# Attention stage of a four-layer graph kernel: clipping on GpSimd, counts by way of PSUM, unrolled code

### What is the reference?

```python
q = (embeds[rows] @ qW).reshape(e, HEADS, dh)
k = (embeds[cols] @ kW).reshape(e, HEADS, dh)
v = (embeds[cols] @ vW).reshape(e, HEADS, dh)
scores = jnp.clip(jnp.einsum('ehd,ehd->eh', q, k), -10.0, 10.0)
exp_s = jnp.exp(scores)
norms = jax.ops.segment_sum(exp_s, rows, num_segments=nvar)[rows]
w = exp_s / (norms + 1e-08)
res = jax.ops.segment_sum(w[:, :, None] * v, rows, num_segments=nvar).reshape(nvar, d)
return embeds + res
```

### What does the change do?

GpSimd gets the clipping on both sides for all four heads, in place in `ex`, one operation for each tile. ScalarE takes two plain exponents of two heads each, with no Relu. TensorE copies each tile's counts to PSUM by a matmul with an f16 identity (`exact`), with two buffers. VectorE multiplies the clipped exponents with the counts out of PSUM. PSUM is laid out anew: two tensors of two score banks, two accumulators, two count buffers. Scores go four tiles ahead, counts three. The loops over the query blocks are unrolled in full, on all engines. The sums of a block are copied out three tiles into the next block; the load of the next layer's table is issued by SyncE instead of GpSimd, and the maximum over that table is taken at tile 75 instead of 24.

```diff
+            exact = sb("exact", [P, P], F16)
...
+                pair_ps = [main.enter_context(nc.psum_tensor(f"score_pair{k}", [P, HP2, 512], F32)) for k in range(2)]
+                acc = main.enter_context(nc.psum_tensor("att_acc", [P, 2, 512], F32))
+                c_ps = [main.enter_context(nc.psum_tensor(f"count_copy{k}", [P, 512], F32)) for k in range(2)]
...
+                AHEAD, CAHEAD, OUT = 4, 3, 3
...
                     @block.gpsimd
+                        def clipped(n):
+                            e.wait_ge(s_ex[1], n + 1)
+                            ins = e.tensor_scalar(ex[n % UR][:], ex[n % UR][:], EXP_HIGH, EXP_LOW, ALU.min, ALU.max)
+                            ins.then_inc(s_clip, 1)
...
                     @block.tensor
+                        def counts(n):
+                            e.wait_ge(s_c[n % CR], 16 * (n // CR + 1))
+                            if n >= 2:
+                                e.wait_ge(s_pr, n - 1)
+                            e.matmul(c_ps[n % 2][:, 0:QC], exact[:], cring[:, n % CR, :], start=True, stop=True).then_inc(s_cc, 1)
...
+                        for n in range(1, TILES):
+                            if n + AHEAD < TILES:
+                                scores(n + AHEAD, 0)
+                            sums(n)
+                            if n + AHEAD < TILES:
+                                scores(n + AHEAD, 1)
+                            if n + CAHEAD < TILES:
+                                counts(n + CAHEAD)
...
                     @block.scalar
-                            e.activation(short[j % UR][:], first_ps[:, 0:QC], ACT.Relu, bias=ten[:],
-                                         scale=negs[:]).then_inc(s_short, 1)
-                            e.activation(ex[j % UR][:, 1:H, :], rest_ps[j % 2][:, :, 0:QC], ACT.Exp,
-                                         scale=poss[:]).then_inc(s_rest, 1)
-                            e.activation(ex[j % UR][:, 0, :], short[j % UR][:], ACT.Exp, bias=ten[:],
-                                         scale=-1.0).then_inc(s_ex, 1)
+                        for n in range(TILES):
+                            for k in range(2):
+                                e.wait_ge(s_sc[k], n + 1)
+                                if k == 0 and n >= UR:
+                                    e.wait_ge(s_pr, n - UR + 1)
+                                e.activation(ex[n % UR][:, k * HP2:(k + 1) * HP2, :], pair_ps[k][:, :, 0:QC], ACT.Exp,
+                                             scale=poss[:]).then_inc(s_ex[k], 1)
...
                     @block.vector
-                            e.tensor_scalar(ex[j % UR][:, 1:H, :], ex[j % UR][:, 1:H, :], EXP_HIGH, None,
-                                            ALU.min).then_inc(s_capped, 1)
...
-                            e.scalar_tensor_tensor(pr[j % UR][:], ex[j % UR][:], EXP_LOW,
-                                                   cring[:, j % CR, :].unsqueeze(1).to_broadcast([P, H, QC]),
-                                                   ALU.max, ALU.mult).then_inc(s_pr, 1)
+                        def masked(n):
+                            e.wait_ge(s_cc, n + 1)
+                            e.wait_ge(s_clip, n + 1)
+                            if n >= UR:
+                                e.wait_ge(s_pv, n - UR + 1)
+                            e.tensor_tensor(pr[n % UR][:], ex[n % UR][:],
+                                            c_ps[n % 2][:, 0:QC].unsqueeze(1).to_broadcast([P, H, QC]),
+                                            ALU.mult).then_inc(s_pr, 1)
```

More of the change, by code:

```diff
@@ L1127, in gnn_kernel, with load_counts @@
             s_c = [sem(f"l1_c{k}") for k in range(CR)]
-            def load_counts(e, b, j):
-                e.dma_start(cring[:, j % CR, :], c_dram[j, :, bass.ds(b * QC, QC)]).then_inc(s_c[j % CR], 16)
+            exact = sb("exact", [P, P], F16)
+            def load_counts(e, n):
+                b, j = divmod(n, NT)
+                e.dma_start(cring[:, n % CR, :], c_dram[j, :, b * QC:(b + 1) * QC]).then_inc(s_c[n % CR], 16)
             pj = ExitStack()
@@ L1169, in _ @@
                         e.memset(bmost[:], 0.0).then_inc(s_z, 1)
-                        e.wait_ge(s_z, 3)
+                        e.tensor_copy(exact[:], ident[:]).then_inc(s_z, 1)
+                        e.wait_ge(s_z, 4)
                     @block.sync
@@ L1174, in _ @@
                         e.dma_start(vw[:], a["vW"]).then_inc(s_vw, 16)
-                        for j in range(CR):
-                            load_counts(e, 0, j)
+                        for n in range(CR):
+                            load_counts(e, n)
                         store_piece(e, 0)
@@ L1230, in gnn_kernel @@
                 UR = 5
-                short = [sb(f"short{k}", [P, QC], F32) for k in range(UR)]
                 ex = [sb(f"ex{k}", [P, H, QC], F32) for k in range(UR)]
                 pr = [sb(f"pr{k}", [P, H, QC], F32) for k in range(UR)]
-                ten = sb("ten", [P, 1], F32)
                 poss = sb("poss", [P, 1], F32)
[L1236 to L1241, removed]
+                HP2 = H // 2
+                pair_ps = [main.enter_context(nc.psum_tensor(f"score_pair{k}", [P, HP2, 512], F32)) for k in range(2)]
+                acc = main.enter_context(nc.psum_tensor("att_acc", [P, 2, 512], F32))
+                c_ps = [main.enter_context(nc.psum_tensor(f"count_copy{k}", [P, 512], F32)) for k in range(2)]
+                s_sc = [sem(f"l1_score{k}") for k in range(2)]
+                s_ex = [sem(f"l1_ex{k}") for k in range(2)]
+                s_cc, s_clip, s_pr, s_pv, s_acc, s_poss, s_pad = (
+                    sem("l1_" + k) for k in ("cc", "clip", "pr", "pv", "acc", "poss", "pad"))
                 s_bd, s_bd_in = sem("l1_bd"), sem("l1_bd_in")
-                AHEAD = 3
+                AHEAD, CAHEAD, OUT = 4, 3, 3
+                TILES = NQB * NT
+                RELATIONS_AT = NT + 2
+                LARGEST_AT = 3 * NT
                 with nc.Block() as block:
@@ L1246, in _ @@
                     def _(e):
+                        def clipped(n):
+                            e.wait_ge(s_ex[1], n + 1)
+                            ins = e.tensor_scalar(ex[n % UR][:], ex[n % UR][:], EXP_HIGH, EXP_LOW, ALU.min, ALU.max)
+                            ins.then_inc(s_clip, 1)
                         e.memset(xt[:, NQB * QC:], 1.0).then_inc(s_pad, 1)
                         e.wait_ge(s_pad, 1)
[L1249 to L1252, removed]
+                        for n in range(TILES):
+                            clipped(n)
+                            if n == NT:
+                                e.wait_ge(s_pieces[2], 64)
+                                e.memset(bd[:], 0.0).then_inc(s_pad, 1)
+                                e.wait_ge(s_pad, 2)
                         e.wait_ge(s_bd, 2)
@@ L1259, in _ @@
                         COPIES = {CR + 2: (2, 1), 14: (1, 0), 19: (2, 0)}
[L1260 to L1268, removed]
+                        for n in range(CR, TILES):
+                            if n in COPIES:
+                                load_copies(e, *COPIES[n])
+                            if n == RELATIONS_AT:
+                                e.wait_ge(s_pad, 2)
+                                load_relations(e, 0, s_bd_in)
+                            e.wait_ge(s_cc, n - CR + 1)
+                            load_counts(e, n)
@@ L1270, in _, with scores @@
                     @block.tensor
                     def _(e):
-                        def scores(b, j, first=False):
-                            if first and j in first_keys:
+                        def scores(n, k):
+                            b, j = divmod(n, NT)
+                            if k == 0 and b == 0 and j in first_keys:
                                 e.wait_ge(s_spread[1][first_keys.index(j)], SPREAD)
[L1275 to L1287, removed]
+                            if k == 0 and n == NT:
+                                for piece in (1, 2):
+                                    e.wait_ge(s_spread[0][piece], SPREAD)
+                            if n:
+                                e.wait_ge(s_ex[k], n)
+                            for h in range(HP2):
+                                mm = e.matmul(pair_ps[k][:, h, 0:QC], ka[0:D, k * HP2 + h, j * P:(j + 1) * P],
+                                              qa[0:D, k * HP2 + h, b * QC:(b + 1) * QC], start=True, stop=True)
@@ new lines, in scores, with sums @@
+                            mm.then_inc(s_sc[k], 1)
+                        def counts(n):
[3 more added lines that the diff above has]
+                            e.matmul(c_ps[n % 2][:, 0:QC], exact[:], cring[:, n % CR, :], start=True, stop=True).then_inc(s_cc, 1)
+                        def sums(n):
+                            b, j = divmod(n, NT)
+                            e.wait_ge(s_pr, n + 1)
+                            if j == 0 and b >= 2:
```

(80 more changed lines are left out.)

### Where does the old version spend its time?

How to read it: one execution, slowest core, us unless ns; L and a number is a source line. 1 busy time by engine, 2 the same in 40 slices (tenths; PEclk the granted TensorE clock), 3 DMA queues, 4 the chain that set the end, 5 groups by cost and what they waited for, 6 DMA issues and landing times. The chain is left out here.

```text
span 2467.5 us, 64202 instructions
## 1 busy us (share of the span) xinstructions
PE 2131.4 (86%) x22305; PEld 1792.1 (73%) x22306; DVE 1956.1 (79%) x2888; ACT 1285.4 (52%) x2996; POOL 591.3 (24%) x879
## 2 busy tenths in 40 slices
PE   2888887899999998776766666999999999999897
PEld 2777777899999998211111113799998599999787
DVE  8899998655565665899999996888887698888446
ACT  1888888333333332899999994432221622221323
POOL 3444443000000000200000001355554255555000
PEclk8999999899999999999999996999999999999799
DMA  2344444100010100511111113423233423232810
GB/s 67 147 165 170 167 168 160 69 29 28 28 41 29 41 15 14 140 47 41 42 42 41 42 41 129 138 73 85 73 86 64 181 72 86 72 86 45 299 43 21
DMA packets 94267, 205.36 MB, mean 83 GB/s; under 512 B 21204, under 2 KB 60756, under 8 KB 93952
## 3 DMA queue, kind: packets, MB, share of 16 engines
q1 hardware_dynamic: 80384, 182.39, 21.2%
q0 software_dynamic: 13696, 20.25, 4.3%
HBM read 116.99 MB, written 84.76 MB: 82 GB/s over the span
## 5 line engine op out<-in xcount | busy, mean ns | idle before, releaser
L1884 PE MATMUL l_bank<-tab,mask 128*128 128x192 f16 x7600 | 637.9, 247 | 7.3 <-PEq L1715 3.5
L1884 PEld LDWEIGHTS l_bank<-tab,mask 128*128 128x128 f16 x7600 | 630.9, 98 | 10.0 <-issue 9.3
L1470 DVE TENSOR_SCALAR mask<-code 128x1600 int32<-128x1600 int32 x304 | 543.7, 1815 | 95.8 <-PE l_bank L1884 70.6
L1860 POOL DMA_INDIRECT ggot<-table_dram,gidx x408 | 387.1, 949 | 265.4 <-PE l_bank L1884 204.9
L1351 DVE SCALAR_TENSOR_TENSOR pr<-ex,cring 128x1568 f32<-128x1568 f32 x200 | 356.3, 1782 | 0.0
L1289 PE MATMUL att_acc<-pr,v 128*32 128x392 f32 x1600 | 179.0, 520 | 147.6 <-DVE pr L1351 137.9
L891 PE MATMUL sums<-onehots,ct 128*128 128x192 f16 x3125 | 264.7, 248 | 11.3 <-issue 4.9
L891 PEld LDWEIGHTS sums<-onehots,ct 128*128 128x128 f16 x3125 | 261.8, 99 | 14.1 <-issue 7.6
L891 PE MATMUL sums<-u,ct 128*128 128x192 f16 x3125 | 259.1, 246 | 0.0
L891 PEld LDWEIGHTS sums<-u,ct 128*128 128x128 f16 x3125 | 258.0, 98 | 0.0
L1325 ACT ACTIVATE ex<-score_rest,poss 128x1176 f32<-128x1176 f32 x200 | 248.2, 1241 | 0.9 <-PE score_rest L1281 0.9
(11 more groups left out here) (349 smaller groups left out, 3143.0 us busy)
## 6 DMA issues: line engine op xcount, KB each, us to landing
code<-code_dram SPq DMA_DIRECT2D x38, 800.0 KB
code_dram<-flat SPq DMA_DIRECT2D x100, 200.0 KB, 1.9
ct_dram<-ct SPq DMA_DIRECT2D x25, 800.0 KB, 3.5
c_dram<-flat SPq DMA_DIRECT2D x25, 800.0 KB, 3.4
ct_again<-ct_dram SPq DMA_DIRECT2D x25, 800.0 KB, 16.9
cring<-c_dram SPq DMA_DIRECT2D x200, 98.0 KB, 1.9
table_dram<-tab SPq DMA_DIRECT2D x50, 384.0 KB, 2.3
flat<-code_dram SPq DMA_DIRECT2D x19, 800.0 KB, 4.4
```

The lines of the kernel that those rows point to most:

```text
L1470: e.tensor_scalar(turned.rearrange("p (s q d) -> p s q d", q=NQ, d=DQ // 2), words.rearrange("p (q s d) -> p s q d", q=NQ, d=DQ // 2), abs ...
L1860: e.indirect_dma_start(ggot[:, k, j, :], None, table_dram[:, :], bass.IndirectOffsetOnAxis(ap=gidx[:, k, j:j + 1], axis=0)).then_inc(s_ggo ...
L1884: mm = e.matmul(acc[k][:, 0:2 * D], mask[:, r % MR, s, :], tab[:, s, r, :], start=(r == 0 and s == 0), stop=(r == R - 1 and s == NT - 1))
```

### How fast was the old version?

| what | value |
|---|---|
| median of 3 runs | 2467.38 us (2464.18 to 2469.9) |
| profiled execution, span | 2467.5 us |
| PE busy | 2131.4 us (86%) |
| DVE (VectorE) busy | 1956.1 us (79%) |
| ACT (ScalarE) busy | 1285.4 us (52%) |
| POOL (GpSimd) busy | 591.3 us (24%) |
| first and last exponent of three heads start at | 1003.7 and 1480.6 us |
| 1150 to 1250 us: busy PE, DVE, ACT, POOL | 70.16, 100.00, 97.26, 0.00 us |
| 1150 to 1250 us: granted clock, DMA share | 0.98, 0.16 |

### What was predicted before the run?

The prediction took VectorE to bound the attention stage: its 476 us would fall to about 357 us, saving some 119 us, from 2467 to about 2350 us, with a range of 2325 to 2440 us.

### Did it help?

The edit saved 4.1% of the run time.

The changed kernel took 2365.73 us (median of 4 runs, 2364.83 to 2366.91) beside 2465.8 us for the kernel before. The ratio is 0.9593, with a 95% interval of 0.958 to 0.9607: about 100 us faster.

What follows compares the result with a forecast made beforehand.

Steps and rivals of the forecast that it cites:

- VectorE bound the stage before: Attention stage: VectorE's two operations, 0.76 and 1.78 us, fill 2.38 us a tile without gap; about 476 us for 200 tiles.
- GpSimd's clip costs nearer to its cast than to its integer multiply, so it keeps up: GpSimd's clip of 1,568 float columns in the attention stage: 1.72 us at the cast's rate, fast enough; no row had it.
- The 4.46 us that the rate of the integer multiply would have made: Strongest way to the other side: GpSimd's clip at 4.46 us a tile, 892 us the stage, about 2883 us; slower: 0.16.
- Reading the counts from PSUM costs VectorE 0.05 us: VectorE's remaining multiply in the attention stage: 0.05 us allowed on top of the 1.70 us start to start.
- VectorE would go on setting the pace, at about 1.75 us: Attention stage after the change: VectorE at about 1.75 us a tile, TensorE also taken as 1.75 us, ScalarE's exponents 1.65 us.
- three engines lie close together and that small handshakes will show: Attention tile: VectorE 1.75 us, TensorE 1.75 us and ScalarE 1.65 us lie close, so small handshakes will show.
- The stage would take about 357 us: 350 for the tiles, the rest for the copies of the sums and a longer filling: VectorE's attention stage: 350 us for the tiles, about 357 us with eight copies of sums and longer pipeline filling.
- The sum, 2350 us: Whole kernel: 476 less about 357 saves some 119 us, 2467 to about 2350 us; chance of faster 0.81.

### Why was the prediction right, and where it missed?

The main cause of the measured gain is that the clip left VectorE for an engine that had been nearly idle in this stage and was fast enough. Before, VectorE's two operations filled 2.38 us a tile without a gap; after, the tile takes 1.78 us, and over 200 tiles that is 0.6 x 200 = 120 us, of which 100 us came through. With the clip alone put back on VectorE, and all else of the change kept, the kernel took 2510 us instead of 2366, with 2.58 us a tile.

- *VectorE bound the stage before.* Right: it had no gap, the tile got shorter when its clip left, and with the clip back on VectorE it was busy without a gap again.
- *GpSimd's clip costs nearer to its cast than to its integer multiply, so it keeps up.* Right. The cast's rate gave 1.72 us; the clip took 1.49 us. The 4.46 us that the rate of the integer multiply would have made did not come.
- *Reading the counts from PSUM costs VectorE 0.05 us.* The prediction had no row for this. It took the copy of the counts as a small cost, and it was the condition of the gain: with the counts read from SBUF instead, the multiply and the clip kept each other out, the tile took 3.00 us, and the kernel 2590 us, slower than before. The allowance itself was not needed: the multiply took 1.79 us, as long as the old operation, and where VectorE had work in store the next one started 1.70 us after it, as before. The prediction did not ask what the copy was for and left out this way to the other side.
- *VectorE would go on setting the pace, at about 1.75 us.* This step failed, and that the number is near (1.78 us measured) is luck. With a multiply of half the length two tiles still took 3.55 us, and GpSimd too waited, for ScalarE, 0.24 to 0.32 us a tile. Nor is it TensorE's amount of work: without the copies of the counts two tiles also took 3.55 us. What sets the pace is a circle of ScalarE and TensorE over two tiles: each pair of heads has one place in PSUM, the refill of the first pair waits for its exponent, the sums stand between the two refills, and the second exponent waits for the second refill. With both refills ahead of the sums, the work being the same, the tile went to 1.86 us. The circle is read from the trace and borne out by these three runs; that opening it makes the tile faster is not shown. The prediction did say that three engines lie close together and that small handshakes will show; they did. That VectorE shows as busy 99% in mid-stage is a coincidence of lengths.
- *The stage would take about 357 us: 350 for the tiles, the rest for the copies of the sums and a longer filling.* This is the term that was too small: from the first to the last multiply it took 368.9 us, and that leaves out the filling. Of the 18.9 us above 350, 10.0 us go with a new wait that the prediction did not see. SyncE's queue waits 8.3 us for GpSimd, which now fills the next layer's table between two clips, and then issues 18 loads of that table in one go, for 7.3 us; the loads of counts stand behind all this, and VectorE waits 6.55 and 1.43 us and less. With these loads issued one by one and ten tiles later the stretch took 358.9 us and the kernel 2350.9 us; how the 10.0 us divide between the wait and the burst stays open. The rest is 1.78 against 1.75 us a tile, some 5 us, and waits of 4 us in the first tiles, which were not tried apart. In those tiles (1012 to 1024 us) the granted clock was 0.53, near the lower of TensorE's two levels (1.2 GHz), and the sums of a tile took 1.53 us instead of 0.87.
- *The sum, 2350 us:* measured 2365.7 us. The saving was 100 us against 117 forecast.

What also stays open are the few microseconds by which the kernels differ outside the attention.

### What carries over to other kernels?

An operation taken from the engine that bounds a stage is worth its start-to-start time, not more (here 0.68 us a tile, of which 0.60 were gained), and only until the next limit; that may be a circle of waits through a single buffer and not any engine's amount of work. Before work is put on GpSimd beside VectorE, look where the operands of both lie: here a copy of one operand to PSUM made the difference between 2366 and 2590 us. Look also at what else stands in a queue that feeds the inner loop: here 15.6 us without a load of counts, a wait for another engine and a burst of small loads, stood against a ring of five tiles, 8.9 us of work, and the stage got 10.0 us shorter when both were gone.

### What did the runs show of the hardware?

- A clip of 128 x 1,568 floats with two bounds, in place in SBUF, took 1.49 us on GpSimd and 0.96 us on VectorE, while an integer multiply of 806 columns took GpSimd 2.29 us in the kernel before.
- A VectorE multiply with two SBUF operands and a GpSimd clip, each wanting to run all the time, came to 3.00 us a pair, and both records grew to 3.0 us; each engine shows as busy 100% from 1150 to 1350 us, so the wait appears in no idle time.
- The multiply with one operand in PSUM lasted 1.77 to 1.79 us, no longer than the old operation with both in SBUF (1.78 us).
